# Attention edge layer of a graph network: sums in six PSUM banks, three small tiles in one bank, and the steps of three engines in another order

## The chip, the cores and the metric

The kernel runs on one core of a Trainium2 chip. Its time is the device time of one execution, in microseconds (us). Five engines work side by side, each through its own list of instructions: TensorE (PE, with its weight loads as PEld), VectorE (DVE), ScalarE (ACT), GpSimd (POOL) and SyncE (SP). They wait for one another by semaphores.

## The reference, cut to what matters

The program is a stack of four graph layers over 6250 nodes and 106250 edges, sorted by destination. The change touches the edge part of the second layer, a graph attention with eight heads of 32 features. For every edge from `src` to `dst`:

```
logits = leaky_relu(a_s[src] + a_d[dst], 0.2)          # 8 heads
m      = segment_max(logits, dst)
e      = exp(logits - m[dst])
den    = segment_sum(e, dst)
out    = segment_sum(e * h[src], dst) / den            # 8 x 32 features
```

`h` is a table of 256 features per node, `a_s` and `a_d` are two terms per node and head.

## The kernel before, in words

`edges_gat` (from line 1065) takes the edges in 832 tiles of 128. Four tiles are a batch (`GT` = 4), four batches a segment (`NB` = 4), so there are 52 segments (`ITERS`). Per tile GpSimd gathers 128 rows of 264 numbers, the features and the source terms of each edge, into a ring of three segments (`rows`, L1170). The sums of a tile go to a window of 128 nodes that begins at the tile's first destination: ScalarE writes a 0/1 selection matrix (`sel`, L1201 and L1208), TensorE multiplies it with the scaled rows into one PSUM bank (`psa`, three planes of 128 columns, `windows`, L1490), and VectorE adds the bank to the accumulator `acc` (`add`, L1390). Each addition waits until the one before is complete, since windows overlap.

The terms of the destinations are brought to the edges the other way: a transposed selection (`sel_t`, L1189 and L1194, two buffers) times the terms of the window (`win`, loaded by SyncE) gives `att_ps` (`expand`, L1476, products of eight columns).

Since `leaky_relu` rises monotonically, the largest logit of a node is that of its largest source term, so the maxima are taken over source terms. `values` (L1428) transposes the source terms into `val_ps`, VectorE scans them by destination within tiles (`tile_maxima`, L1303 to L1308), TensorE collects the ends of tiles (`tile_ends`, L1435), VectorE chains them over the segment (`carries`, L1316 to L1320), TensorE spreads them (`carry_lanes`, L1441), VectorE scans again (`maxima`, L1328 to L1339), and TensorE transposes back into `val_ps` (`edge_maxima`, L1446). Then VectorE forms logits and their difference (`logits_of`, L1346 to L1356), ScalarE the exponentials (`weights`, L1217 and L1219, one of them into the PSUM tile `w_ps`), and VectorE multiplies the gathered rows (`message`, L1364). Where a node goes over from one segment to the next, its sums so far are rescaled: `falls` (L1454, L1456), `shrink` on ScalarE (L1224, L1230), `spread` (L1463), and two small products on `acc` at the head of the first `add` (L1381, L1383), behind the load of 16 base addresses into registers (`bases_of`).

Three segments are in work at once. In a step of the loop, `c` is the segment whose destination terms are brought up, `m` (one behind) the one that gets its maxima and weights, `a` (two behind) the one whose sums are added. `in_turns` writes out four steps, then a loop whose body holds six, then the steps that drain. Each engine has its own list, written out by hand in its function `step`, and that order alone sets what stands behind what. GpSimd's list has no loop. Its gather of a batch waits until the sums of the same batch three segments earlier are done (`win_done`).

The eight PSUM banks of the stage: one each for `att_ps`, `psm` (the small products of the chain), `val_ps` and `w_ps`, four for `psa`, one for each tile of a batch.

Of the kernel before, what the change touches and what calls it, by code (L numbers as in the profile page):

```python
# [19 lines left out]
ALU = mybir.AluOpType  # L20
# [1044 lines left out]
def edges_gat(nc, dram, sh, acc):  # L1065
# [4 lines left out]
    SH = SEG * HEADS  # L1070
    with Phase(nc, "l1") as ph:
# [53 lines left out]
        added = S("added", GT)  # L1125
# [7 lines left out]
        with nc.Block() as block:  # L1133
# [43 lines left out]
            def _(act):  # L1177
# [61 lines left out]
                def step(at):  # L1239
                    c, m = at(0), at(1)  # L1240
                    if m:
                        copy_src(m)
                        copy_att(m)
                    for b in range(NB):
                        if c:
                            offset_t(c, b)
                        if m:
                            offset(m, b)
                        if c:
# [7 lines left out]
                in_turns(act, step, 1, ITERS)  # L1257

            @block.vector
            def _(dve):  # L1260
                regs = [dve.alloc_register(f"l1_base{t}") for t in range(SEG)]
# [105 lines left out]
                def bases_of(c):  # L1367
                    dve.load(regs, sh["dst_sb"][0:1, bass.ds(c.n * SEG, SEG)])
                    return [dve.snap(r, min_val=0, max_val=PAD_DST) for r in regs]

                def add(c, b, all_bases, rescale=False):

                    g = c.n * NB + b
                    bases = all_bases[b * GT:(b + 1) * GT]
                    if rescale and isinstance(c.n, int) and c.n == 0:
                        dve.wait_ge(acc_zero, 1)
                    if rescale:
                        dve.wait_ge(alpha_ps, c.n + 2)
                        dve.wait_ge(added, GT * (g + 1))
                        a = acc[:, 0:KH, bass.ds(bases[0], 1)]  # L1380
                        nc.vector.tensor_tensor(a, a, psm[:, spread_at:spread_at + KH].unsqueeze(2), ALU.mult)  # L1381
# [1616 lines left out]
```

## Time and profile before

| | |
|---|---|
| three runs | 5425.35, 5419.41, 5423.67 us; median 5423.67 us |
| profiled execution | 5419.15 us, span 5417.4 us |
| mean granted clock of TensorE | 0.892 of full speed |
| busy over the span | PE 4424.5 us (82%), DVE 3879.1 (72%), POOL 3395.0 (63%), ACT 2002.4 (37%) |
| the stage of the change | about 1725 to 2838 us from the start of the span |

The profile shows one execution. A row of a timeline is a run of instructions of one line: start, duration, engine, line, what it writes and reads, their count, and in brackets how long the engine stood idle before them and what ended that. The granted clock is 1.0 at 2.4 GHz and 0.5 at 1.2 GHz.

### The profile page before, as it was taken

What the parts mean: (1) busy time and instruction counts of PE and PEld (TensorE: products, weight loads), DVE (VectorE), ACT (ScalarE), POOL (GpSimd) and SP (SyncE); (2) the same over time, 40 slices, a digit from 0 to 9 for tenths busy, and PEclk for the clock granted to TensorE, in tenths of its full rate; (3) what the DMA queues carried; (4) which work ended last, traced back from release to release, by engine and by line L of the source; (5) the groups of instructions that cost most, each with busy time, mean ns of one, the idle gap of its engine ahead of it and who ended that gap; (6) DMA issues with size and microseconds to landing.
All of it is one profiled execution on the core that took longest, in us unless ns stands there. A gap on an engine that the chain in (4) does not pass through costs nothing. (4 is left out here: it accounts for less than half of the span.)

```text
span 5417.4 us, 106742 instructions
## 1 busy us (share of the span) xinstructions
PE 4424.5 (82%) x24965; PEld 3550.2 (66%) x24965; DVE 3879.1 (72%) x8460; ACT 2002.4 (37%) x3796; POOL 3395.0 (63%) x3492
## 2 busy tenths in 40 slices
PE   5999999999895888888886555556557899999693
PEld 4888888888675888888875555555555566666231
DVE  5999999999764878888878444444446677777673
ACT  3676667667425555556644200000003000000470
POOL 2777777777315776767740577777764777777273
PEclk8999999999997888988987777777777999999796
DMA  6333333333234555555535333333335111111243
GB/s 200 113 103 105 104 102 104 105 102 104 80 113 116 132 126 126 128 124 126 128 80 166 103 110 109 109 109 109 107 108 153 40 37 37 40 34 29 55 115 109
DMA packets 452024, 555.48 MB, mean 103 GB/s; under 512 B 213168, under 2 KB 322148, under 8 KB 451552
## 3 DMA queue, kind: packets, MB, share of 16 engines
q0 software_dynamic: 154128, 374.88, 25.5%
q1 hardware_dynamic: 290585, 172.07, 11.7%
q10 hardware_dynamic: 6840, 3.36, 0.3%
q8 instruction: 160, 2.62, 0.2%
q14 instruction: 311, 2.55, 0.1%
HBM read 497.40 MB, written 59.40 MB: 103 GB/s over the span
## 5 line engine op out<-in xcount | busy, mean ns | idle before, releaser
L507 POOL DMA_INDIRECT l_rows<-tmp_tab,l_idx x832 | 882.6, 1061 | 375.6 <-issue 252.9
L1170 POOL DMA_INDIRECT l_rows<-tmp_tab,src_sb x832 | 792.3, 952 | 324.5 <-issue 235.5
L1890 POOL DMA_INDIRECT l_rows<-tmp_tab,src_sb x812 | 767.7, 946 | 253.1 <-issue 238.1
L1976 PE MATMUL l_psa<-l_sel,l_rows 128*128 128x128 f32 x3248 | 576.0, 351 | 408.4 <-issue 214.6
L1976 PEld LDWEIGHTS l_psa<-l_sel,l_rows 128*128 128x128 f32 x3248 | 534.7, 258 | 449.7 <-issue 252.9
L2128 POOL DMA_INDIRECT l_rows<-tmp_tab,src_sb x695 | 656.7, 945 | 234.7 <-issue 202.2
L805 PE MATMUL l_psw<-l_fw,l_ssp 128*128 128x256 f32 x3328 | 763.1, 382 | 0.0
L1916 DVE TENSOR_TENSOR acc<-acc,l_psa 128x256 f32 x832 | 350.8, 422 | 536.5 <-PE l_psa L1976 449.0
L805 PEld LDWEIGHTS l_psw<-l_fw,l_ssp 128*128 128x128 f32 x3328 | 615.9, 190 | 154.1 <-issue 77.3
L2239 PE MATMUL l_found<-l_tabs,l_hot 128*128 128x384 f32 (+1 forms) x1872 | 651.1, 501 | 0.0
L1490 PE MATMUL l_psa<-l_sel,l_rows 128*128 128x128 f32 x3328 | 603.0, 310 | 56.4 <-DVE acc L1390 54.9
L1490 PEld LDWEIGHTS l_psa<-l_sel,l_rows 128*128 128x128 f32 x3328 | 509.2, 219 | 73.5 <-DVE acc L1390 61.5
L1390 DVE TENSOR_TENSOR acc<-acc,l_psa 128x384 f32 x832 | 460.3, 553 | 102.8 <-DVE acc L1383 9.6
L2239 PEld LDWEIGHTS l_found<-l_tabs,l_hot 128*128 128x128 f32 x1872 | 347.7, 191 | 251.8 <-issue 66.6
L818 PEld LDWEIGHTS l_psa<-l_sel,l_msg 128*128 128x128 f32 x3328 | 408.0, 192 | 15.2 <-issue 1.6
L818 PE MATMUL l_psa<-l_sel,l_msg 128*128 128x128 f32 x3328 | 411.9, 276 | 1.3 <-DVE acc L725 1.3
L656 ACT ACTIVATE l_mag<-l_psz,l_fb 128x512 f32<-128x512 f32 x416 | 261.6, 679 | 393.6 <-PE l_psz L792 393.6
L2325 ACT ACT_TABLE_LOAD x1 | 1.3, 1283 | 997.0 <-PEq L127 997.0
L1490 PE MATMUL l_psa<-l_sel,l_wx 128*128 128x128 f32 x1664 | 358.6, 301 | 0.0
L705 DVE TENSOR_TENSOR l_msg<-l_psw,l_fb 128x512 f32<-128x512 f32 x416 | 282.6, 680 | 88.5 <-issue 85.9
L725 DVE TENSOR_TENSOR acc<-acc,l_psa 128x256 f32 x832 | 339.6, 408 | 1.7 <-DVE acc L725 0.6
L2511 ACT ACT_TABLE_LOAD x1 | 1.3, 1283 | 902.3 <-PEq L147 902.3
(359 smaller groups left out, 7773.9 us busy)
## 6 DMA issues: line engine op xcount, KB each, us to landing
l_rows<-tmp_tab,src_sb POOLq DMA_INDIRECT x2339
l_edge<-in_edge_t SPq DMA_DIRECT2D x104, 256.0 KB
l_own<-tmp_tab SPq DMA_DIRECT2D x1280, 1.0 KB
l_own<-tmp_tab ACTq DMA_DIRECT2D x1280, 1.0 KB
l_own<-tmp_tab ACTq DMA_DIRECT2D x1280, 0.2 KB
l_own<-tmp_tab SPq DMA_DIRECT2D x1280, 0.2 KB
tmp_x<-n_X SPq DMA_DIRECT2D x39, 512.0 KB
n_X<-in_x SPq DMA_DIRECT2D x26, 512.0 KB
```

The source lines that it names most:

```text
L507: nc.gpsimd.indirect_dma_start(out=rows[r][:, t, :], out_offset=None, in_=table[:, :], in_offset=bass.IndirectOffsetOnAxis(ap=idx[q][:, j: ...
L725: nc.vector.tensor_tensor(a, a, psa[:, t * D:(t + 1) * D].rearrange("p (k r) -> p k r", k=KH), ALU.add).then_inc(added, 1)
L805: last = nc.tensor.matmul(psw[:, t * D:(t + 1) * D], ssp[b % 2][:, k, t * P:(t + 1) * P], fw2[:, k, :], start=(k == 0), stop=(k == KH - 1))
L818: last = nc.tensor.matmul(psa[:, t * D + k * P:t * D + (k + 1) * P], msg[b % 2][:, t, k * P:(k + 1) * P], sel[b][:, t, :], start=True, sto ...
L1170: nc.gpsimd.indirect_dma_start(out=rows[r][:, j, :], out_offset=None, in_=dram["tab1"][:, :], in_offset=bass.IndirectOffsetOnAxis(ap=sh["s ...
L1390: nc.vector.tensor_tensor(a, a, part, ALU.add).then_inc(added, 1)
L1490: last = nc.tensor.matmul(psa[:, col:col + P], left, sel[c.p][:, j, :], start=True, stop=True)
L1890: nc.gpsimd.indirect_dma_start(out=rows[g % ROWS][:, t, :], out_offset=None, in_=table[:, :], in_offset=bass.IndirectOffsetOnAxis(ap=sh["s ...
L1916: nc.vector.tensor_tensor(a, a, p, ALU.add).then_inc(added, 1)
L1976: last = nc.tensor.matmul(by_tile(g)[0:n, t, k * P:(k + 1) * P], left[:, f:f + n], sel[b][:, t, :], start=True, stop=True)
L2128: nc.gpsimd.indirect_dma_start(out=rows[g % ROWS][:, t, :], out_offset=None, in_=table[:, :], in_offset=bass.IndirectOffsetOnAxis(ap=sh["s ...
L2239: last = nc.tensor.matmul(found_of(n)[:, 0:SPANS[j] * H3].rearrange("p (h n) -> p h n", n=H3), hot[n % BUFS][:, j, :], tabs[:, j:j + (SPAN ...
```

## The change

- `psa` has six banks (`DEEP`), and tile after tile takes the next one (`bank_of`). A product waits until the bank's addition six tiles back is done, no longer four.
- `psm`, `val_ps` and `att_ps` become parts of one bank, `steps_ps`. Waits are added that keep engines apart there: the first two `expand` behind the tile maxima, the last two behind the carries, `copy_att` behind the spread, and the rescaling behind `values`.
- TensorE does `expand` two by two, and `falls` behind the third batch of sums.
- VectorE does the rescaling at the head of a step, and loads the base addresses one step earlier, ahead of the logits, into one of two sets of registers.
- ScalarE copies the destination terms before the source terms. The transposed selections of the first two batches are made one segment earlier, at the end of the step (`EARLY`), so its lag is two steps.

```
+    DEEP = 6
+    EARLY = 2
...
-        att_ps = ph.ps("att_ps", 512)[:, 0:SH]
-        psm = ph.ps("psm", 512)
-        val_ps, w_ps = ph.ps("val_ps", 512)[:, 0:SH], ph.ps("w_ps", 512)[:, 0:SH]
-        psa = ph.ps("psa", GT * 512)
+        steps_ps = ph.ps("steps_ps", 512)
+        psm, val_ps, att_ps = (steps_ps[:, i * SH:(i + 1) * SH] for i in range(3))
+        w_ps = ph.ps("w_ps", 512)[:, 0:SH]
+        psa = ph.ps("psa", DEEP * 512)
+        bank_of = lambda c, b, t: (c.r * SEG + b * GT + t) % DEEP * 512
```

ScalarE:

```
                 def copy_att(c):
                     act.wait_ge(exp_in, c.n * NB + 3 * NB)
                     act.wait_ge(logits, c.n + 1)
+                    act.wait_ge(alpha_ps, c.n + 1)
...
                 def step(at):
-                    c, m = at(0), at(1)
+                    n, c, m = at(0), at(1), at(2)
                     if m:
+                        copy_att(m)
                         copy_src(m)
-                        copy_att(m)
                     for b in range(NB):
-                        if c:
+                        if c and b >= EARLY:
                             offset_t(c, b)
...
+                    if n:
+                        for b in range(EARLY):
+                            offset_t(n, b)
+                            select_t(n, b)
```

VectorE:

```
+                def load_bases(c):
+                    dve.load(regs[c.p], sh["dst_sb"][0:1, bass.ds(c.n * SEG, SEG)])
...
+                def rescale(c, later):
...
+                    dve.wait_ge(alpha_ps, c.n + 2)
+                    if later:
+                        dve.wait_ge(val_done, later.n + 3)
+                    dve.wait_ge(added, c.n * SEG + DEEP)
+                    a = acc[:, 0:KH, bass.ds(base, 1)]
+                    nc.vector.tensor_tensor(a, a, psm[:, spread_at:spread_at + KH].unsqueeze(2), ALU.mult)
+                    a = acc[0:HEADS, KH, bass.ds(base, 1)]
+                    nc.vector.tensor_tensor(a, a, alpha[:, :], ALU.mult).then_inc(scaled, 1)
...
-                        dve.wait_ge(added, (g + 1) * GT + t)
+                        dve.wait_ge(added, g * GT + t + DEEP)
...
                 def step(at):
                     c, m, a = at(0), at(1), at(2)
+                    if a:
+                        rescale(a, m)
                     if m:
                         tile_maxima(m)
                     if a:
                         message(a, 1)
-                        bases = bases_of(a)
-                        add(a, 0, bases, True)
+                        add(a, 0)
...
                     if m:
+                        load_bases(m)
                         logits_of(m)
```

TensorE:

```
                 def step(at):
                     c, m, a = at(0), at(1), at(2)
+                    if m:
+                        pe.wait_ge(ends_done, m.n + 1)
                     if c:
                         expand(c, 0)
+                        expand(c, 1)
                     if m:
                         tile_ends(m)
                     if a:
                         windows(a, 1)
+                    if m:
+                        pe.wait_ge(carry_done, m.n + 2)
                     if c:
-                        expand(c, 1)
+                        expand(c, 2)
+                        expand(c, 3)
                     if m:
                         carry_lanes(m)
                     if a:
                         windows(a, 2)
-                    if c:
-                        expand(c, 2)
                     if m:
                         edge_maxima(m)
-                        falls(m)
                     if a:
                         windows(a, 3)
-                    if c:
-                        expand(c, 3)
                     if m:
+                        falls(m)
                         spread(m)
                     if c:
                         values(c)
                     if m:
                         windows(m, 0)
```

TensorE at the end of a segment's third batch of sums, before: the last tile of the second batch, a product of destination terms (`l_att_ps`), the transposed maxima (L1446), the falls, and the third batch.

```order
L1490 MATMUL l_psa<-l_sel,l_wx 128x128
L1476 MATMUL l_att_ps<-l_win,l_sel_t 128x8 x4
L1446 MATMUL l_val_ps<-ident,l_both 128x128
L1454 MATMUL l_psm<-ident,l_lrelu 8x1
L1456 MATMUL l_psm<-l_minus,l_lrelu 8x1
L1490 MATMUL l_psa<-l_sel,l_rows 128x128 x2
```

TensorE now, from the last tile of the third batch (L1509) on: the falls (L1473, L1475), the spread (L1482), the transposed source terms (L1447), and the first batch of the next segment.

```order
L1509 MATMUL l_psa<-l_sel,l_wx 128x128
L1473 MATMUL l_steps_ps<-ident,l_lrelu 8x1
L1475 MATMUL l_steps_ps<-l_minus,l_lrelu 8x1
L1482 MATMUL l_steps_ps<-l_alpha,l_feat_t 128x1 x2
L1447 MATMUL l_steps_ps<-ident,l_src_v 128x128
L1509 MATMUL l_psa<-l_sel,l_rows 128x128 x2
```

The falls have moved from ahead of the third batch to behind it, and the product of destination terms is no longer there.

VectorE at the head of a step in the loop, before: the scans (L1303 to L1308), a message (L1364), the load of the base addresses (L1368), and the rescaling (L1381, L1383).

```order
L1303 SCALAR_TENSOR_TENSOR l_scan<-l_pen,l_val_ps 128x128
L1304 SCALAR_TENSOR_TENSOR l_scan<-l_pen,l_val_ps 128x128
L1308 TENSOR_TENSOR l_ends<-l_tile_of,l_scan 128x32
L1364 TENSOR_TENSOR l_rows<-l_rows,l_w_ps 128x4x256
L1368 REGISTER_ALU
L1368 TENSOR_LOAD dst_sb
L1369 ISA x2
L1379 ISA
L1381 ISA
L1381 TENSOR_TENSOR acc<-acc,l_psm 128x2
L1383 ISA
L1383 TENSOR_TENSOR acc<-acc,l_alpha 8x1
```

And now, in the steps ahead of the loop (L1391 and L1393 are the rescaling, L1311 to L1316 the scans, L1372 the message):

```order
L1391 ISA
L1391 TENSOR_TENSOR acc<-acc,l_steps_ps 128x2
L1393 ISA
L1393 TENSOR_TENSOR acc<-acc,l_alpha 8x1
L1311 SCALAR_TENSOR_TENSOR l_scan<-l_pen,l_steps_ps 128x128
L1312 SCALAR_TENSOR_TENSOR l_scan<-l_pen,l_steps_ps 128x128
L1316 TENSOR_TENSOR l_ends<-l_tile_of,l_scan 128x32
L1372 TENSOR_TENSOR l_rows<-l_rows,l_w_ps 128x4x256
```

The load of the registers has left this place, and the rescaling stands ahead of the scans.

## Rows read from the trace of the kernel before

**Rows 1.** Windows, the stage: us, busy PE, PEld, DVE, ACT, POOL, clock, DMA, GB/s.
```profile
1725.00:2838.00 1113.00, 955.32 (x7314) 922.30 (x7314) 903.28 (x1960) 641.88 (x1726) 753.23 (x794) 0.90 0.50 122
```

**Rows 2.** Instructions of line 1381: count, min/median/max ns, first and last start.
```profile
L1381 DVE TENSOR_TENSOR acc<-acc,l_psm x52: 157/158/160, 1729.8 to 2824.0; 128x2 f32 x52
```

**Rows 3.** Waits in the stage, VectorE: us in total, times, longest us.
```profile
DVE acc L1381 <- issue: 32.5, 52, 0.9
DVE l_scan L1303 <- PE l_val_ps L1428: 29.8, 41, 1.4
DVE l_scan L1303 <- issue: 20.8, 9, 3.0
...
DVE acc L1390 <- PE l_psa L1490: 6.7, 12, 0.7
```

**Rows 4.** Waits in the stage, GpSimd.
```profile
POOL l_rows L1170 <- issue: 224.2, 736, 0.3
...
POOL l_rows L1170 <- PE l_psa L1490: 81.2, 58, 3.6
```

**Rows 5.** Timeline of VectorE in one segment.
```profile
2199.79 0.42 DVE L1303 TENSOR_TENSOR_SCAN l_scan<-l_pen,l_val_ps 128x128 f32<-128x128 f32 x1 [0.28 <-PE l_val_ps L1428]
...
2200.66 1.22 DVE L1364 TENSOR_TENSOR l_rows<-l_rows,l_w_ps 128x1024 f32<-128x1024 f32 x1
...
2212.68 0.28 DVE L1346 TENSOR_TENSOR l_logit<-l_src_v,l_att 128x128 f32<-128x128 f32 x1
...
2214.04 2.62 DVE L1390 TENSOR_TENSOR acc<-acc,l_psa 128x384 f32 x4
2216.57 1.22 DVE L1364 TENSOR_TENSOR l_rows<-l_rows,l_w_ps 128x1024 f32<-128x1024 f32 x1
...
2222.25 0.42 DVE L1303 TENSOR_TENSOR_SCAN l_scan<-l_pen,l_val_ps 128x128 f32<-128x128 f32 x1 [1.33 <-PE l_val_ps L1428]
```

**Rows 6.** Timeline of TensorE, the end of the same segment.
```profile
2213.74 0.19 PE L1454 MATMUL l_psm<-ident,l_lrelu 128*8 128x1 f32 x2 [1.70 <-DVE l_lrelu L1353]
...
2214.65 1.22 PE L1490 MATMUL l_psa<-l_sel,l_rows 128*128 128x128 f32 x4 [0.66 <-DVE acc L1390]
...
2219.93 1.30 PE L1476 MATMUL l_att_ps<-l_win,l_sel_t 128*128 128x8 f32 x8
...
2221.70 0.33 PE L1428 MATMUL l_val_ps<-ident,l_src_v 128*128 128x128 f32 x1
2221.86 0.61 PE L1490 MATMUL l_psa<-l_sel,l_rows 128*128 128x128 f32 x4
...
2224.54 0.96 PE L1476 MATMUL l_att_ps<-l_win,l_sel_t 128*128 128x8 f32 x8
...
2226.02 0.71 PE L1490 MATMUL l_psa<-l_sel,l_rows 128*128 128x128 f32 x4 [0.36 <-DVE acc L1390]
```

**Rows 7.** Windows by granted clock, columns as in rows 1.
```profile
2210.80:2213.80 3.00, 1.30 (x15) 1.10 (x13) 2.93 (x9) 0.00 (x0) 2.25 (x3) 1.00 0.52 133
2213.80:2220.60 6.80, 6.14 (x32) 6.04 (x33) 5.38 (x10) 1.08 (x5) 3.73 (x5) 0.50 0.52 115
2220.60:2237.70 17.10, 14.04 (x120) 13.44 (x121) 13.48 (x32) 12.59 (x34) 13.05 (x14) 1.00 0.51 131
...
2237.70:2241.10 3.40, 3.40 (x19) 3.40 (x18) 3.03 (x5) 0.00 (x0) 1.89 (x2) 0.50 0.52 109
```

**Rows 8.** Timelines of ScalarE and of the DMA queue of SyncE, the same segment.
```profile
2202.01 0.71 ACT L1189 ACTIVATE l_sel_t<-l_rel_b,l_minus 128x512 f32<-128x512 uint8 x1
...
2206.61 0.62 ACT L1194 ACTIVATE l_sel_t<-l_sel_t 128x512 f32<-128x512 f32 x1
...
2213.06 10.11 SPq L1147 DMA_DIRECT2D l_win<-tmp_att_tab  x16
```

**Rows 9.** Timelines of ScalarE and TensorE at a return of the loop.
```profile
2023.17 0.31 ACT L1236 ACTIVATE l_src_v<-l_rows 128x128 f32<-128x128 f32 x1 [3.29 <-issue]
...
2030.80 1.05 PE L1476 MATMUL l_att_ps<-l_win,l_sel_t 128*128 128x8 f32 x8 [2.49 <-ACT l_sel_t L1194]
```

More of the change, by code:

```diff
@@ L1124, in edges_gat @@
         win_done = S("win_done", RING * NB * GT)
-        added = S("added", GT)
+        added = S("added", DEEP)
         spare = [s[0:HEADS, :, :].rearrange("h t e -> h (t e)") for s in sel]
@@ L1248, in step @@
                             offset(m, b)
-                        if c:
+                        if c and b >= EARLY:
                             select_t(c, b)
@@ L1255, in step @@
                         shrink(m)
-                in_turns(act, step, 1, ITERS)
+                in_turns(act, step, 2, ITERS)
             @block.vector
             def _(dve):
-                regs = [dve.alloc_register(f"l1_base{t}") for t in range(SEG)]
+                regs = [[dve.alloc_register(f"l1_base{p}_{t}") for t in range(SEG)] for p in range(2)]
                 ch = Chain(dve, link_p)
@@ L1365, in message, with base_of, add @@
                                             ALU.mult).then_inc(msg_done, 1)
[L1367 to L1371, printed above, removed]
-                    g = c.n * NB + b
[L1374 to L1381, printed above, removed]
-                        a = acc[0:HEADS, KH, bass.ds(bases[0], 1)]
-                        nc.vector.tensor_tensor(a, a, alpha[:, :], ALU.mult).then_inc(scaled, 1)
+                def load_bases(c):
+                    dve.load(regs[c.p], sh["dst_sb"][0:1, bass.ds(c.n * SEG, SEG)])
+                def base_of(c, j):
+                    return dve.snap(regs[c.p][j], min_val=0, max_val=PAD_DST)
+                def rescale(c, later):
+                    if isinstance(c.n, int) and c.n == 0:
+                        dve.wait_ge(acc_zero, 1)
+                    base = base_of(c, 0)
+                    dve.wait_ge(alpha_ps, c.n + 2)
[6 more added lines that the diff above has]
+                    nc.vector.tensor_tensor(a, a, alpha[:, :], ALU.mult).then_inc(scaled, 1)
+                def add(c, b):
+                    g = c.n * NB + b
+                    bases = [base_of(c, b * GT + t) for t in range(GT)]
+                    if b == 0:
                         dve.wait_ge(scaled, c.n + 1)
@@ L1386, in add @@
                         dve.wait_ge(win_done, (g + RING * NB) * GT + t + 1)
-                        dve.wait_ge(added, (g + 1) * GT + t)
+                        dve.wait_ge(added, g * GT + t + DEEP)
                         a = acc[:, :, bass.ds(bases[t], P)]
-                        part = psa[:, t * 512:t * 512 + PLANES * P].rearrange("p (k c) -> p k c", c=P)
+                        at = bank_of(c, b, t)
+                        part = psa[:, at:at + PLANES * P].rearrange("p (k c) -> p k c", c=P)
                         nc.vector.tensor_tensor(a, a, part, ALU.add).then_inc(added, 1)
@@ L1403, in step @@
                         message(a, 2)
[L1404 removed]
+                        add(a, 1)
                     if m:
@@ L1494, in step @@
                     c, m, a = at(0), at(1), at(2)
+                    if m:
+                        pe.wait_ge(ends_done, m.n + 1)
                     if c:
                         expand(c, 0)
+                        expand(c, 1)
                     if m:
@@ L1500, in step @@
                         windows(a, 1)
+                    if m:
+                        pe.wait_ge(carry_done, m.n + 2)
                     if c:
-                        expand(c, 1)
+                        expand(c, 2)
+                        expand(c, 3)
                     if m:
@@ L1506, in step @@
                         windows(a, 2)
-                    if c:
-                        expand(c, 2)
                     if m:
                         edge_maxima(m)
-                        falls(m)
                     if a:
                         windows(a, 3)
-                    if c:
-                        expand(c, 3)
                     if m:
+                        falls(m)
                         spread(m)
```

7 lines of the change are left out of this document (3 added, 4 removed).

## The prediction

> **What bounds the kernel now.** The change lies in one stage, the edge loop of the attention layer, so I read the busy times of that stage first [rows 1]. In 1113 us none of the engines is busy all the time: TensorE 955 us, VectorE 903, GpSimd 753, ScalarE 642, at a mean granted clock of 0.90. The stage does 52 segments of 16 tiles; the rescaling instruction runs once in each, and its first and last start give (2824.0 - 1729.8) / 51 = 21.45 us for a segment [rows 2].
>
> Next the waits of VectorE [rows 3]. Per segment it stands idle 32.5 / 52 = 0.62 us before the rescaling (the 16 base addresses are loaded there), 29.8 / 52 = 0.57 for the transposed logits `val_ps`, 20.8 / 52 = 0.40 at the same line without a releaser, and 6.7 / 52 = 0.13 for sums of TensorE: together 1.73. What is left, 19.7 us, is VectorE's own pace. It is more than its busy time, 903 / 52 = 17.4, since each addition waits until the one before is complete (four in a row take 2.62 us [rows 5]). GpSimd comes next [rows 4]: a gather takes 753.2 / 794 = 0.95 us [rows 1] and the next is issued 224.2 / 736 = 0.30 later, so 16 need 20.1 us; it waits for TensorE 81.2 us in all. So VectorE and TensorE together set the pace, GpSimd is a floor 1.3 us below it, and the ring of three segments lets it run ahead.
>
> Then the timelines of one segment. On VectorE [rows 5] 12.9 us pass from the scan at 2199.79 to the logits at 2212.68, and 9.57 from there to the next scan, of which 1.33 is the wait for `val_ps`. On TensorE [rows 6] one sees why `val_ps` is late: it has nothing to do until the falls at 2213.74 (1.70 us), then waits 0.66 for a bank, and then a batch of four tiles takes 5.28 us (2214.65 to 2219.93) where the next one takes 2.68 (2221.86 to 2224.54). The clock rows say why [rows 7]: in the 3.0 us before 2213.80 TensorE was busy 1.30 us, and from there it was granted 1.2 GHz for 6.8 us. A lean stretch of about 1.5 us (product, tile ends and 0.36 idle, 2224.54 to 2226.02) lies inside 17 us at 2.4 GHz; shorter spells of 1.2 GHz last 3.4 us (2237.70).
>
> **The change part by part.** I count from the start of the logits (0) and speak of one segment in the middle of the loop.
>
> *Six banks and the order on TensorE.* The falls no longer stand ahead of the third batch, so that batch can start as soon as its messages are scaled, at about 0.1. Its first two tiles find free banks; the last two wait for the first two additions after the logits, which begin at 2214.04 - 2212.68 = 1.36 and take 0.66 each: 2.0 and 2.7. The batch ends at 2.7 + 0.67 = 3.4, not at 7.2. Falls, two small activations, the spread, the copies of the two logit terms and the transposes follow one another, with the 0.33 of the transposes about 2.3 us (an estimate from instructions of 0.15 to 0.3 us and as much between two engines, since their order is new): `val_ps` stands at 5.7 instead of 9.35.
>
> *VectorE.* Moving the load of the base addresses behind the third message takes away the 0.62: the load runs under a message of 1.2 us. If that cover fails, 0.62 stays. The rescaling goes to the head of the step, with the same two instructions, and waits for `val_ps`; everything of VectorE is queued behind it. VectorE comes there at about 7.8 (3.89 to the message at 2216.57, 1.2 for it, 2.62 for four additions), so 2.1 us cover that wait. Its own pace stays 19.7; I take 19.75.
>
> *The new waits of TensorE.* The products of the destination terms share a bank with the tiles that VectorE reads, so the first two batches of them now wait for the tile maxima: 7.8 + 0.5 for the rescaling (two instructions of 0.16 and their hand-over) + 0.9 for the scans (2199.79 to 2200.66) = 9.2. TensorE is done with the first batch of sums at 5.5 + 2.68 = 8.2 and idles 1.0 us. Behind the wait are both products, the tile ends and the next batch of sums. The second new wait, for the carries, comes at about 13.2 and TensorE gets there at 13.8: covered.
>
> *ScalarE.* It has two buffers for the transposed selections, so it can start the third one only when the first product is through (10.1), and it needs 5.2 us to finish the third and the fourth [rows 8]. The fourth product can start at 15.35, while TensorE is there at 14.7: 0.6 us idle. The path of a segment is then 9.2 + 0.9 + 5.25 + 0.9 (fourth product) + 0.4 (lanes, an estimate) + 2.68 + 0.5 (transposes and hand over) = 19.8, next to VectorE's 19.75. No DMA is moved in its queue. The loads of the windows are issued within 10.1 us from 2213.06 on [rows 8], which is 0.4 to 10.5 in my count; the products that read the batches come at 9.2, 10.1, 13.8 and 15.4, each some 2 us or more behind its last load.
>
> *The clock.* From 8.2 to 11.2 (1.0 idle, two products with eight columns, the tile ends) TensorE is lean for 3.0 us, like the stretch that lost the clock in the trace; the other lean stretches are about 2.1 us (3.4 to 5.5) and up to 2.8 (13.8 to 16.6), between the two cases that the rows show. A fall costs a batch at most 5.28 - 2.68 = 2.6 us; in the rows the short spells of 1.2 GHz are 3.4 us, worth half of it, 1.7. Of that, the 0.6 that TensorE would have waited for ScalarE are free: 1.1. I put it at six segments in ten, 0.65; the bounds are 0 and 2.6.
>
> *Ends of the loop.* The loop body holds six segments, so there are seven returns. At each, ScalarE stands 3.29 us and TensorE 2.49 [rows 9], VectorE up to 3.0, which makes most of its 0.40 per segment [rows 3]. Before, ScalarE's return ended ahead of a copy for which nothing was waiting. Now its lag is two, its return falls one segment earlier than those of the others, and `val_ps` waits for the copy behind it: 3.29 less the 2.1 of cover, 1.2 us at most, and more where the clock falls on top. TensorE's return now ends ahead of the products on its path: 2.5. I take 0.65 per segment in place of 0.40; bounds 0.4 and 1.0.
> The Trainium skill (Runtime: NRT & Kernel Launch, Instruction fetch mechanics) says that a taken branch to code outside the small instruction window stalls until it is fetched. The trace agrees with 2.5 to 3.3 us on three engines; the rule speaks against the change, since a stall that was hidden now lies on the path, but it gives no other sum than the rows.
>
> The sum: 19.8 + 0.65 + 0.65 = 21.1 against 21.45, 0.35 to 0.4 us in each of 52 segments, some 20 us. The profiled execution took 5419.15 us (span 5417.4); 5399 remains. The median of the three runs shown lies 4.5 us higher, so I predict 5403 us.
>
> **Rivals.**
> 1. *The clock holds* (no fall in the new lean stretches). For it: the stretch of 1.5 us lost nothing, and none of the new ones has a gap of 1.7 us with nothing in it. Against it: 3.0 us at 8.2. A segment then takes 19.8 + 0.4 = 20.2, next to GpSimd's 20.1: (21.45 - 20.2) x 52 = 65 us, 5359.
> 2. *No change*: the falls come as often as before, only elsewhere, in most segments at 8.2 or at 13.8 (there the full 1.7), and the returns take 1.0. 19.8 + 1.0 x 0.8 + 0.8 = 21.4: 5421. For it: in the trace every segment loses the clock once, and the total lean time of TensorE hardly changes, since its work is the same.
> 3. *Slower*, by one mechanism: the row falls, shrink, spread, copy, copy, transposes. It is serial over two engines with nothing else on TensorE, 2.1 us by my count. If the hand-overs take half a microsecond more, this stretch also loses the clock. Then the first batch of sums runs at 1.2 GHz from 5.5 to 10.8 instead of 8.2, the products start 1.6 late, and the fall at 8.2 is still there. In half of the segments this is +0.8 on average, on top of the forecast's 21.1: 21.9, +25 us, 5448. It decides from the point where `val_ps` comes later than about 6.5. For it: at present the copy of the source terms stands ahead of the other, and nothing waits for it. Against it: the whole row would have to take 3.3 us, with 1.2 us of work in it by the durations above.
> The Trainium skill (PSUM — Partial Sum Buffer, PSUM bank collisions raise a hardware error) asks that engines sharing a bank be ordered by semaphores for the bank, not for the address. That rule is why the added waits exist, and it speaks against putting three tiles in one bank. No run here shows a collision. With a bank for each the products could start at 8.2, 1.0 us sooner.
>
> That the change does not do what it says is not likely: the order of the instructions shows every move.
>
> **How the numbers follow.** Forecast 0.36, clock holds 0.20, no change 0.24, slower 0.20. About 11 us, 0.2%, is what a measurement can tell from none. Faster is the forecast and the first rival, 0.56; the same 0.24; slower 0.20. The forecast's own range is 5383 to 5423: 0.35 to 0.95 for the clock and 0.55 to 0.75 for the returns. The whole range reaches to the first rival and half way to the third: 5358 to 5436.
>
> **What would show it.** Right: the idle time ahead of the rescaling without a releaser goes; TensorE's wait for `l_lrelu` goes; its waits for additions (0.66 and 0.36 in the rows) go but for the last two tiles of a step; a new wait of TensorE before the products, for the tile maxima, of about 1 us a segment; 1.2 GHz behind that wait in most segments; GpSimd's wait for TensorE falls from 81 us to about 60. Wrong: a segment near 20.2 (the clock held), or long spells of 1.2 GHz that begin at the transposes (the third rival), or a wait of VectorE for `val_ps` above the 0.57 of today.

## The result and the profile after

The changed kernel takes 5492.71 us (median of four runs, 5486.15 to 5499.48) against 5421.87 before: 1.0132 of it, 95% interval 1.0116 to 1.0148. I had predicted 5403, and at most 5436. It is 71 us slower where I expected 19 us less.

Nearly all of the loss lies in the edge loop. Here are the windows of the stage in the changed kernel (columns as in [rows 1]); the second line is a stretch that lies within the stage in every kernel of this document:

```profile
1725.00:2910.00 1185.00, 1025.89 (x7292) 972.00 (x7293) 905.25 (x1960) 672.30 (x1730) 754.39 (x795) 0.86 0.47 114
...
1725.00:2770.00 1045.00, 905.59 (x6402) 858.60 (x6402) 790.98 (x1717) 599.95 (x1538) 689.22 (x727) 0.85 0.48 118
```

VectorE and GpSimd are busy as long as before (905 and 754 us), ScalarE 30 us longer and TensorE 71, at a mean granted clock of 0.86 in place of 0.90. The rescaling instruction (line 1391 now) gives the length of a segment:

```profile
L1391 DVE TENSOR_TENSOR acc<-acc,l_steps_ps x52: 157/158/160, 1734.2 to 2902.6; 128x2 f32 x52
```

(2902.6 - 1734.2) / 51 = 22.91 us against 21.45 [rows 2]; 1.46 x 51 = 74 us. The two profiled executions lie 80 us apart (5499.48 and 5419.15); another 4.4 of that pass before the first rescaling (1734.2 against 1729.8). The waits of the stage:

```profile
POOL l_rows L1173 <- PE l_psa L1509: 174.3, 107, 5.8
ACT l_sel_t L1192 <- PE l_steps_ps L1495: 133.3, 71, 5.5
...
DVE l_lanes L1336 <- PE l_steps_ps L1460: 63.6, 51, 5.3
DVE l_logit L1354 <- PE l_steps_ps L1465: 51.2, 51, 2.9
...
PE l_steps_ps L1495 <- DVE l_ends L1316: 24.0, 22, 2.4
DVE acc L1391 <- issue: 22.9, 7, 3.5
...
ACT l_att L1217 <- issue: 18.4, 7, 2.8
PE l_steps_ps L1495 <- ACT l_sel_t L1197: 16.9, 28, 0.6
...
PE l_steps_ps L1473 <- DVE l_lrelu L1361: 1.8, 1, 1.8
```

What the change was to remove is gone: VectorE stands ahead of the rescaling without a releaser only at seven returns of the loop (22.9 us), not in 52 segments [rows 3], and TensorE waits for `l_lrelu` once. But VectorE now waits for TensorE in the middle of nearly every segment, 63.6 us for the lanes and 51.2 for the transposed maxima ahead of the logits. Together these are 2.2 us a segment; before, the same two waits were 0.4 and 4.9 us in the whole stage:

```profile
DVE l_logit L1346 <- PE l_val_ps L1446: 4.9, 6, 1.1
...
DVE l_lanes L1328 <- PE l_psm L1441: 0.4, 1, 0.4
```

ScalarE waits 133 us for the products that free its two `sel_t` buffers. TensorE has become the engine that is late. A segment on TensorE without a return, one of the longer ones (22.7 us from the rescaling at 2216.84 on), and the start of the logits on VectorE ahead of it:

```profile
2208.59 0.27 PE L1465 MATMUL l_steps_ps<-ident,l_both 128*128 128x128 f32 x1
...
2211.04 0.71 PE L1509 MATMUL l_psa<-l_sel,l_rows 128*128 128x128 f32 x4 [0.84 <-DVE acc L1407]
...
2212.59 0.20 PE L1473 MATMUL l_steps_ps<-ident,l_lrelu 128*8 128x1 f32 x2
...
2214.59 0.33 PE L1447 MATMUL l_steps_ps<-ident,l_src_v 128*128 128x128 f32 x1 [0.67 <-ACT l_src_v L1240]
...
2218.39 1.92 PE L1495 MATMUL l_steps_ps<-l_win,l_sel_t 128*128 128x8 f32 x16 [0.58 <-DVE l_ends L1316]
...
2222.26 1.06 PE L1509 MATMUL l_psa<-l_sel,l_rows 128*128 128x128 f32 x4
...
2224.81 1.85 PE L1495 MATMUL l_steps_ps<-l_win,l_sel_t 128*128 128x8 f32 x16
2226.59 0.40 PE L1460 MATMUL l_steps_ps<-l_chain,l_head_t 8*128 8x32 f32 x2
...
2229.79 1.06 PE L1509 MATMUL l_psa<-l_sel,l_rows 128*128 128x128 f32 x4
```
```profile
2208.90 0.29 DVE L1354 TENSOR_TENSOR l_logit<-l_src_v,l_att 128x128 f32<-128x128 f32 x1 [1.86 <-PE l_steps_ps L1465]
```

The row from the falls to the transposes is as I counted it (2212.59 to 2214.92, 2.3 us), and the transposes end 6.0 us after the start of the logits at 2208.90 (forecast: 5.7). What differs is the clock. Windows cut where the granted clock changes, as in [rows 7]: the same stretch, and then one with a return of ScalarE's loop.

```profile
2207.70:2221.40 13.70, 11.13 (x93) 10.25 (x93) 10.86 (x24) 6.89 (x22) 9.53 (x10) 1.00 0.55 119
2221.40:2224.80 3.40, 3.40 (x18) 3.40 (x17) 2.98 (x8) 3.40 (x9) 1.91 (x2) 0.50 0.53 143
2224.80:2228.20 3.40, 3.40 (x31) 3.34 (x30) 2.14 (x6) 2.75 (x5) 2.34 (x3) 1.00 0.22 66
2228.20:2231.60 3.40, 3.40 (x18) 3.40 (x18) 1.62 (x4) 0.26 (x1) 1.50 (x3) 0.50 0.58 158
2296.50:2303.30 6.80, 3.77 (x32) 3.27 (x31) 5.90 (x13) 0.85 (x4) 5.23 (x6) 1.00 0.47 99
2303.30:2310.10 6.80, 6.00 (x28) 5.90 (x29) 4.86 (x12) 4.17 (x12) 2.36 (x3) 0.50 0.46 119
...
2317.00:2323.80 6.80, 6.80 (x32) 6.71 (x33) 2.87 (x7) 2.11 (x4) 2.44 (x4) 0.50 0.38 96
```

In this segment 1.2 GHz comes twice, behind the products of 2218.39 and behind those of 2224.81, and each time a batch of sums that VectorE will wait for takes longer. Other segments without a return lose the clock once, at the transposes, in the first batch of sums, and keep it behind the products; these take 20.2 to 21.4 us. One of them, 21.1 us from the rescaling at 2260.60 on:

```profile
2258.43 0.33 PE L1447 MATMUL l_steps_ps<-ident,l_src_v 128*128 128x128 f32 x1 [0.75 <-ACT l_src_v L1240]
```
```profile
2258.90:2262.30 3.40, 3.40 (x17) 3.40 (x17) 2.90 (x9) 3.07 (x9) 2.61 (x3) 0.50 0.50 110
2262.30:2286.20 23.90, 20.97 (x176) 19.63 (x175) 19.96 (x43) 15.00 (x40) 17.32 (x19) 1.00 0.54 129
```

At the return it is twice 6.8 us. The timelines of ScalarE, TensorE and VectorE there:

```profile
2303.48 0.28 ACT L1217 ACTIVATE l_att<-l_steps_ps 128x128 f32<-128x128 f32 x1 [2.53 <-issue]
```
```profile
2304.10 0.47 PE L1447 MATMUL l_steps_ps<-ident,l_src_v 128*128 128x128 f32 x1 [2.50 <-ACT l_src_v L1240]
2304.39 1.22 PE L1509 MATMUL l_psa<-l_sel,l_rows 128*128 128x128 f32 x4
...
2309.66 2.07 PE L1495 MATMUL l_steps_ps<-l_win,l_sel_t 128*128 128x8 f32 x16
```
```profile
2304.80 0.16 DVE L1391 TENSOR_TENSOR acc<-acc,l_steps_ps 128x2 f32 x1 [0.43 <-PE l_steps_ps L1447]
...
2305.93 0.19 DVE L1316 TENSOR_TENSOR l_ends<-l_tile_of,l_scan 128x32 f32<-128x32 f32 x1
...
2323.58 0.35 DVE L1354 TENSOR_TENSOR l_logit<-l_src_v,l_att 128x128 f32<-128x128 f32 x1 [2.88 <-PE l_steps_ps L1465]
...
2334.43 0.16 DVE L1391 TENSOR_TENSOR acc<-acc,l_steps_ps 128x2 f32 x1 [2.99 <-issue]
```

VectorE loses only 0.43 us directly at ScalarE's return; yet this segment takes 2334.43 - 2304.80 = 29.6 us, with 2.99 of VectorE's own return at its end. Three of the seven returns look like this one; at the other four two segments in a row are long, 26.1 to 26.9 us and 24.4.

### The profile page after: what moved, and what is told of

It reads as the page before. It is cut to its first block and busy times, and to the rows that moved or that the text cites. A ratio compares the mean times of both kernels' runs of the same rounds, so it can differ in the third digit from the quotient of the medians.

```text
span 5497.7 us, 106802 instructions
## 1 busy us (share of the span) xinstructions
PE 4489.1 (82%) x24965; PEld 3592.4 (65%) x24965; DVE 3885.0 (71%) x8460; ACT 2033.0 (37%) x3796; POOL 3401.5 (62%) x3492
## 5 line engine op out<-in xcount | busy, mean ns | idle before, releaser
L1997 PE MATMUL l_psa<-l_sel,l_rows 128*128 128x128 f32 x3248 | 568.0, 347 | 419.5 <-issue 233.4
L1997 PEld LDWEIGHTS l_psa<-l_sel,l_rows 128*128 128x128 f32 x3248 | 527.4, 255 | 459.9 <-issue 265.2
L1509 PE MATMUL l_psa<-l_sel,l_rows 128*128 128x128 f32 x3328 | 635.4, 322 | 39.8 <-DVE acc L1407 32.7
L1509 PEld LDWEIGHTS l_psa<-l_sel,l_rows 128*128 128x128 f32 x3328 | 537.2, 230 | 68.9 <-DVE acc L1407 42.6
L1509 PE MATMUL l_psa<-l_sel,l_wx 128*128 128x128 f32 x1664 | 376.1, 314 | 0.0
```

The costliest lines, as they stand in the source:

```text
L1509: last = nc.tensor.matmul(psa[:, col:col + P], left, sel[c.p][:, j, :], start=True, stop=True)
L1997: last = nc.tensor.matmul(by_tile(g)[0:n, t, k * P:(k + 1) * P], left[:, f:f + n], sel[b][:, t, :], start=True, stop=True)
```

## The experiments

The theories were: A, the clock alone (lean stretches of TensorE); C, the added waits, of the shared bank and of ScalarE's two buffers; D, the returns of the loops. The runs were made in several groups, and the median of the kernel before lay between 5415 and 5427 us in them; so I compare ratios to it, and turn their differences into time with 5422 us. The segment lengths are worked out as above, from the first and last start of the rescaling instruction; they belong to the one profiled execution, which took 5442 us for "before, falls late" and 5498 for "TensorE written out", 9 and 15 us above the medians.

| kernel | median us | ratio to before, 95% | us a segment |
|---|---|---|---|
| before | 5422 | 1 | 21.45 |
| changed | 5492.71 | 1.0132 (1.0116 to 1.0148) | 22.91 |
| before, falls late | 5433.07 | 1.0019 (1.0008 to 1.0029) | 21.84 |
| before, load early | 5398.97 | 0.9962 (0.9947 to 0.9976) | 21.04 |
| changed, lean stretches filled | 5518.72 | 1.0186 (1.0169 to 1.0203) | 23.18 |
| changed, all written out | 5418.28 | 0.9995 (0.9985 to 1.0005) | 21.40 |
| before, all written out | 5383.35 | 0.9933 (0.9916 to 0.9949) | 20.81 |
| changed, ScalarE written out | 5478.01 | 1.0105 (1.0089 to 1.0122) | 22.47 |
| changed, TensorE written out | 5482.97 | 1.0113 (1.0096 to 1.0130) | 22.90 |
| changed, VectorE written out | 5475.58 | 1.0100 (1.0083 to 1.0117) | 22.54 |
| changed, written out, own bank | 5387.12 | 0.9950 (0.9933 to 0.9966) | 20.74 |
| changed, written out, third buffer | 5378.47 | 0.9935 (0.9919 to 0.9952) | 20.53 |
| the same, and own bank | 5377.25 | 0.9911 (0.9894 to 0.9927) | 20.54 |
| changed, ScalarE's loop aligned | 5471.61 | 1.0101 (1.0084 to 1.0118) | 22.58 |
| changed, third buffer | 5458.78 | 1.0058 (1.0042 to 1.0075) | 22.12 |
| changed, third buffer, aligned | 5421.99 | 0.9993 (0.9983 to 1.0002) | 21.41 |
| before, load early, written out | 5370.11 | 0.9917 (0.9900 to 0.9933) | 20.52 |

**Parts of the change alone, on the kernel before.** First the falls behind the third batch, then the load ahead of the logits.

```diff
                         edge_maxima(m)
-                        falls(m)
...
                         expand(c, 3)
                     if m:
+                        falls(m)
                         spread(m)
```

> The kernel before with one edit: TensorE's falls stand behind the third batch of sums and the fourth product, as in the change; four banks stay, nothing else moves. Theory A (the changed kernel loses its time to the clock of TensorE, which falls in two lean stretches of a segment instead of one): the third batch still waits for the first addition behind the logits, since there are four banks, so TensorE is as lean there as before; the falls, ScalarE's two small steps and the spread now follow one another ahead of the transposes, up to 0.9 us more: 0 to +40 us, 5422 to 5462. Rival B (the clock plays no part; the falls held TensorE for 1.70 us a segment and only that was the stall): at least -30 us.

```diff
                     if m:
+                        load_bases(m)
                         logits_of(m)
```

> The kernel before with one edit: the 16 base addresses are loaded ahead of the logits into one of two register sets, as in the change. VectorE's idle 0.62 us ahead of the rescaling should go in every theory. If VectorE were the bound in each segment: -32 us. Since the wait for val_ps (0.57 us a segment) takes over part of it, I expect -10 to -25 us, 5397 to 5412. If the load is not hidden under the message at its new place: no change.

The load early gives 0.0038 x 5422 = 21 us, which is 0.4 us a segment of the 0.62 I counted. The falls late cost 10 us, within the bounds of 0 to 40 that theory A gave; the rival's -30 is out. Neither explains a loss of 71.

**The lean stretches filled (theory A).** The changed kernel, with products of the identity that nobody reads, ahead of the wait for the tile maxima and between the third and the fourth product.

```diff
+                    if m and a:
+                        fill(a, 1, 5)
                     if m:
                         pe.wait_ge(ends_done, m.n + 1)
...
                         expand(c, 2)
+                        if a:
+                            fill(a, 2, 3)
                         expand(c, 3)
```

> The changed kernel with products that nothing reads: five 128x128 products of the identity ahead of TensorE's wait for the tile maxima, and three between the third and the fourth product of destination terms, each into a bank that the next batch overwrites. Theory A (clock): with the lean stretches filled the clock stays at 2.4 GHz through most of a segment, the ordinary segments go from 21 to 23 us to about 20.3, the returns stay: 5400 to 5440, 50 to 90 us faster than the changed kernel, though TensorE does more. Rival C (the added waits for the shared bank alone lengthen the path): no gain, 5490 or up to 20 us slower, as the added products stand on TensorE's path.

The windows of this kernel in the common stretch:

```profile
1725.00:2770.00 1045.00, 930.11 (x7041) 886.25 (x7041) 784.89 (x1699) 595.62 (x1530) 680.77 (x719) 0.90 0.49 118
```

The clock is back at 0.90, as before the change, and the kernel is 0.0054 x 5422 = 29 us slower still: 5518.72 us. That is in neither theory's range (A: 5400 to 5440, C: at most 5510). The fillers lie on TensorE's path themselves, so this does not acquit the clock; it shows that a mean clock of 0.90 does not bring the time back. Nine segments of this kernel touch no spell of 1.2 GHz. They take 20.4 to 20.9 us, fillers included; nearly all others between returns take 21.9 to 24.4. What is left of the spells goes with the longer segments.

**The loops written out (theory D).** The same edit in the changed kernel and in the one before, and for one engine at a time.

```diff
-                in_turns(act, step, 2, ITERS)
+                unrolled_turns(act, step, 2, ITERS)
...
+def unrolled_turns(eng, step, lag, count):
+    for s in range(count + lag):
+        step(lambda j: Turn(s - j) if 0 <= s - j < count else None)
```

> The changed kernel with the loops of ScalarE, VectorE and TensorE in this stage written out, so that there are no returns. Theory D (the returns of the loop cost more in the changed kernel: two segments of every six take 24.4 to 29.7 us): all segments take 21 to 23 us, 50 to 60 us faster than the changed kernel, 5430 to 5445. Rival: the returns cost what they cost before (0.40 us a segment), and the long segments come from elsewhere: some 20 us faster, 5470.

> The kernel before, with the loops of ScalarE, VectorE and TensorE over the 52 segments written out, so that no engine jumps back in this stage. It sizes what the returns cost before the change. Theory D (the change makes a return dearer: 1.5 us a segment after it, by the run of the changed kernel written out, against 0.4 before it, which is what the rows of VectorE show as idle without a releaser): 5421 - 0.4 x 51 = about 5400 us, range 5388 to 5412. Rival (a return was as dear before, and the loss of the changed kernel lies in its ordinary segments): 5421 - 1.5 x 51 = about 5345 us, range 5330 to 5365.

> The changed kernel with ScalarE's loop of the stage written out; VectorE and TensorE still jump back every six segments. Theory D1 (the return of ScalarE, which the change puts one segment ahead of the others and right ahead of the copies for which the transposes wait, is the dear one: segments of 26 to 30 us): most of the 74 us come back, 5430 to 5450 us. Rival D2 (the returns of VectorE and TensorE cost as much as ScalarE's): about half comes back, 5455 us. Rival D3 (any return drops the clock and ScalarE's was only the first to come): hardly anything, 5480 us or more.

> The changed kernel with TensorE's loop of the stage written out; ScalarE and VectorE still jump back. My prediction put TensorE's return on the path (2.5 us ahead of the products): if that is so, 7 x 2.5 = 17 us or more come back, 5465 to 5476 us. Rival (VectorE's return, 3.0 to 3.4 us at the same place, covers that of TensorE, which then waits for VectorE anyway): no more than 5 us, 5487 to 5493.

> The changed kernel with VectorE's loop of the stage written out; ScalarE and TensorE still jump back. If VectorE's return (3.0 to 3.4 us ahead of the rescaling, with the tile maxima and the products of TensorE behind it) is the dear one: 7 x 3 = 21 us or more come back, 5460 to 5472 us. Rival (TensorE's own return stands at the same place and is as long): no more than 7 us, 5485 to 5493.

Without returns the changed kernel is 0.0137 x 5422 = 74 us shorter, more than theory D expected, and the one before 0.0067 x 5422 = 36, which lies between theory D's 20 and its rival's 75. A return costs 74 / 7 = 10.6 us after the change and 5.2 before. So the returns make 38 us of the loss; the other 34 (0.9995 - 0.9933) stay in the ordinary segments. Per segment that is 36 / 51 = 0.7 us before and 1.45 after. One engine alone gives back little: 15 us for ScalarE, 10 for TensorE, 17 for VectorE. None of the three reaches what its first theory asked for (5430 to 5450, 5465 to 5476, 5460 to 5472), and with intervals of some 9 us on either side for each kernel the 10 can't be told from nothing. Their sum, 42, is not the 74; my reading is that what one engine no longer loses, it waits for at the others.

**The added waits, in the written-out kernel (theory C).** First the destination terms in a bank of their own, which takes away the waits for the tile maxima and for the carries, and the one of ScalarE's copy, and leaves five banks for sums; then a third buffer for the transposed selections; then both.

```diff
-    DEEP = 6
+    DEEP = 5
...
+        att_ps = ph.ps("att_ps", 512)[:, 0:SH]
...
-                        pe.wait_ge(ends_done, m.n + 1)
...
-                        pe.wait_ge(carry_done, m.n + 2)
```

> The changed kernel with its loops written out (5418 us), and the destination terms in a bank of their own: five banks of sums in place of six, and without the two waits that TensorE got ahead of its products (for the tile maxima and for the carries) and without the one of ScalarE's copy. Of its segments a third take 22.9 us (two spells of 1.2 GHz), the others 20.8 (one spell). Theory A (the idle time at the added wait, 0.5 to 1.4 us, just after the row of small steps, is where the clock is lost the second time): the second spell goes, 20.8 in all segments, about 5388 us (5380 to 5400). Rival (TensorE waits as long at its next step, and the clock is lost there): no gain, 5410 to 5425.

```diff
-        sel_t = [ph.sb(f"sel_t{i}", [P, RUN]) for i in range(2)]
+        sel_t = [ph.sb(f"sel_t{i}", [P, RUN]) for i in range(3)]
...
-                    act.wait_ge(exp_in, g + 3 + NB)
+                    act.wait_ge(exp_in, g + 2 + NB)
```

> The changed kernel with its loops written out (5418 us), and three buffers for the transposed selections in place of two, so that ScalarE makes the third and the fourth one product earlier. It takes away the 0.6 us that TensorE stands ahead of the fourth product. If the stretch of products, this wait and the lanes is what loses the clock the second time: 5385 to 5400 us. Rival (TensorE only comes 0.6 us earlier to its next wait, for the additions and for the tile maxima): 5412 to 5422 us.

> The changed kernel with its loops written out, three buffers for the transposed selections and the destination terms in a bank of their own (five banks of sums, without the two added waits of TensorE). Apart, these two edits gave 40 and 31 us on 5418. Theory (both take away the same second fall of the clock, and GpSimd's 20.1 us a segment is the next bound): nothing more than the third buffer alone, 5370 to 5382 us. Rival (the added waits cost TensorE idle time of their own): 5345 to 5365 us.

The third buffer alone takes 0.0060 x 5422 = 33 us, the own bank 24, both together 46. All three lie in the ranges of their first theories by the ratio (5387, 5395, 5374). The waits of the written-out kernel with two buffers, and then with three:

```profile
ACT l_sel_t L1197 <- PE l_steps_ps L1500: 85.0, 56, 2.0
...
DVE l_logit L1359 <- PE l_steps_ps L1470: 32.8, 46, 1.9
...
PE l_steps_ps L1500 <- ACT l_sel_t L1202: 23.3, 38, 0.9
...
PE l_steps_ps L1500 <- DVE l_ends L1321: 13.1, 13, 1.3
```
```profile
DVE l_logit L1359 <- PE l_steps_ps L1470: 9.6, 8, 1.4
...
PE l_steps_ps L1500 <- ACT l_sel_t L1202: 0.9, 1, 0.9
```

With two buffers TensorE stands 0.6 us ahead of the fourth product (23.3 / 38); with three it does so once, VectorE's wait for the logits falls from 32.8 to 9.6, and TensorE's wait for the tile maxima, 13 times about 1 us, is gone as well. Those 13 waits lie in the long segments, one in each: by the starts of the rescaling, 14 of 51 (the first one among them, without such a wait) took 22.9 to 23.2 us with two buffers, the others 20.4 to 21.2. The clock divides them the same way. In all 37 of the others 1.2 GHz begins at the transposes, for 3.4 us, and TensorE doesn't wait for the tile maxima; in the 13 it does wait, and 1.2 GHz comes behind the products and again behind the lanes. In windows cut at the clock, a segment with three buffers:

```profile
2206.90:2210.30 3.40, 3.40 (x19) 3.40 (x18) 2.72 (x8) 3.34 (x10) 2.49 (x4) 0.51 0.47 114
2210.30:2227.40 17.10, 15.28 (x130) 14.43 (x130) 14.87 (x32) 10.11 (x27) 12.88 (x14) 1.00 0.57 140
```

There still is a spell of 1.2 GHz in every segment but the first, but now it is the cheap one: in the first batch of sums behind the transposes, where TensorE would else wait for the tile maxima. There it costs next to nothing: most segments take 20.2 to 20.6 us, close to GpSimd's 20.1. Six have a second spell, behind the lanes, and take 21.7. Whether the own bank adds something to the third buffer stays open: 0.9911 and 0.9935 have intervals that overlap, and the segments are equal (20.54 and 20.53).

**Where ScalarE's return falls.** ScalarE's loop is begun after five segments and not after four, so that it jumps back in the segment in which VectorE and TensorE do (and six times, no longer seven); alone, and with the third buffer (loops kept in both). The third buffer with the loops as they are goes between.

```diff
-                in_turns(act, step, 2, ITERS)
+                in_turns(act, step, 2, ITERS, 5)
...
-    peel = count % TURN
+    peel = count % TURN if peel is None else peel
```

> The changed kernel with its loops, ScalarE's loop begun one segment later (five segments ahead of the loop in place of four, seven turns in place of eight), so that ScalarE jumps back in the segment in which VectorE and TensorE do. Theory D4 (the returns cost 11 us instead of 5.5 because ScalarE's falls one segment earlier than the other two, so that a turn has two stalls on the path and the clock falls at each): 5 us for each of seven returns come back, about 5455 us (5445 to 5470). Rival (a return on the path is dear by its length, in whichever segment): 5480 us or more.

> The changed kernel with its loops as they are, and three buffers for the transposed selections in place of two: the one edit that took 40 us off the written-out kernel. Theory F1 (ordinary segments and returns are two separate losses): the ordinary segments get 0.8 us shorter and the seven returns still cost 74 us: 5492 - 40 = 5452 us (5442 to 5462). Rival F2 (the returns cost 11 us each, in place of 5.5, because ScalarE, with two buffers, can't catch up after a stall and TensorE waits for its third and fourth selection in the next segments as well): the returns get as cheap as before the change, 5378 + 38 = about 5416 us (5405 to 5430).

> The changed kernel with three buffers for the transposed selections, and ScalarE's loop begun one segment later, so that it jumps back in the segment in which the others do. If the third buffer leaves the returns as dear as they are (F1): 5452 - 21 = about 5431 us. If the third buffer makes them cheap (F2): 5395 to 5416 us, no more than 10 us under the run with the third buffer alone.

The third buffer takes 40 us with the loops too (1.0132 to 1.0058), and leaves the returns as dear: F1 held, F2 fell. Aligned, the kernel is 17 us shorter with two buffers (of the 35 expected, between the theory and its rival) and 35 us with three, more than F1's 21 and than the 10 that F2 allowed; that is the time before the change (0.9993). With three buffers a return costs (1.0058 - 0.9935) x 5422 / 7 = 9.5 us apart and (0.9993 - 0.9935) x 5422 / 7 = 4.5 aligned; with two, 10.6 and (1.0101 - 0.9995) x 5422 / 7 = 8.2. The two stalls of one turn, on ScalarE and on VectorE, in the changed kernel and then in the aligned one with three buffers:

```profile
2027.44 0.28 ACT L1217 ACTIVATE l_att<-l_steps_ps 128x128 f32<-128x128 f32 x1 [2.66 <-issue]
```
```profile
2055.53 0.16 DVE L1391 TENSOR_TENSOR acc<-acc,l_steps_ps 128x2 f32 x1 [3.35 <-issue]
```
```profile
2027.40 0.28 ACT L1218 ACTIVATE l_att<-l_steps_ps 128x128 f32<-128x128 f32 x1 [2.70 <-issue]
```
```profile
2031.03 0.16 DVE L1392 TENSOR_TENSOR acc<-acc,l_steps_ps 128x2 f32 x1 [2.89 <-issue]
```

They are about as long as they were, but 3.6 us apart in place of 28: the engines stand still together. In the kernel before they also lay close, 5.1 us apart: ScalarE's in [rows 9] at 2023.17, and this one of VectorE.

```profile
2028.25 0.42 DVE L1303 TENSOR_TENSOR_SCAN l_scan<-l_pen,l_val_ps 128x128 f32<-128x128 f32 x1 [2.91 <-issue]
```

**A version that beats both.** The kernel before, with the early load and the loops written out.

> The kernel before with two things only: the base addresses loaded ahead of the logits (two sets of registers, as the change does it), and the three loops of the stage written out. Apart they gave 22 and 38 us. If they add up: 5422 - 60 = about 5362 us. Rival (GpSimd, 16 gathers at 0.95 + 0.30 us = 20.1 us a segment and a few waits, becomes the bound: the written-out kernel stood at 20.81 a segment already): 0.4 us a segment at most on top of the 38, 5365 to 5378 us.

5370.11 us, 0.9917 of the time before. That is the rival's range. By the ratio it is 45 us, where 21 and 36 stand alone; the missing 12 are no more than the three intervals leave open. At 20.52 us a segment the rival's floor, GpSimd, is near. The changed kernel without loops and with a third buffer comes to the same (0.9935, and 0.9911 with the own bank; the intervals overlap), so no run shows a gain of six banks, of the order on TensorE or of the early selections over the early load alone. None of these three was tried by itself.

## Why the prediction was wrong

**The step that failed most is "Ends of the loop".** I put the returns at 0.65 us a segment, 1.0 at most, for 0.40 before. They cost 74 / 51 = 1.45 in the changed kernel and 0.7 in the one before. I saw that ScalarE's return moves a segment ahead, and priced it by what VectorE would lose, 3.29 less 2.1 of cover, 1.2 at most. VectorE lost less (0.43 us at 2304.80), but the stall went through TensorE. TensorE stood 2.50 us ahead of the transposes, was granted 1.2 GHz from 2303.30 on, while it stood, for 6.8 us, and came to the products 3.5 us late (2309.66, while the tile maxima stood at 2306.1). I wrote "more where the clock falls on top" and gave it no number. Nor did I ask how far apart the stalls of one turn lie: 5 us before, 28 after. With three buffers the aligned run gives 35 us back. With two it gives 17, and ScalarE's loop written out 15, so the distance alone does not carry the 38 us; how the returns and the two buffers hang together stays open.

**"ScalarE" is the second.** I counted 0.6 us ahead of the fourth product, and it is 0.6. I added it to a path and left the clock out of it: the thin stretch third product, wait, fourth product, lanes came out as "between the two cases that the rows show", so it got no fall in the forecast. One buffer more is worth 33 to 40 us by the medians and 0.87 x 51 = 44 by the two traces without loops, where the wait is 23 us in all: the 14 long segments become one, and six of 21.7 us.

**"The clock"** put one fall behind the first products in six of ten segments, and none into the row from the falls to the transposes. Without loops it is the other way in 37 of 51 segments: the fall begins at the transposes and the products keep the clock. In 13 it comes behind the products, as I said, and again behind the lanes; such a segment takes 2.1 us more. Nor is the time at 1.2 GHz the measure of its cost: without loops, the kernel with the own bank has a mean granted clock of 0.93 and takes 20.74 us a segment, and the one with the third buffer has 0.90 and takes 20.53. In the common stretch, in this order:

```profile
1725.00:2770.00 1045.00, 915.83 (x7136) 872.68 (x7136) 876.58 (x1914) 657.41 (x1713) 752.04 (x794) 0.93 0.53 129
```
```profile
1725.00:2770.00 1045.00, 943.18 (x7185) 900.61 (x7186) 878.91 (x1928) 665.72 (x1727) 754.26 (x796) 0.90 0.52 129
```

The sum I had for the ordinary segments, 19.8 + 0.65 = 20.45, is 20.53 with the third buffer and 21.40 without; that 20.53 comes so close is luck, since its spells are not where I put them. The error of the whole sum, 22.91 - 21.1 = 1.8 us, is thus about half returns (1.45 for 0.65) and half ordinary segments (21.40 for 20.45).

**What held.** The idle time at the load goes (21 us alone); the wait for `l_lrelu` goes; the transposes end 6.0 us behind the start of the logits; the new wait for the tile maxima is about 1.1 us (24.0 / 22), though only in 22 segments, since in most of the others TensorE comes late from a first batch at 1.2 GHz. GpSimd's wait for TensorE did not fall to 60 us; it rose to 174. My rival for slower named the right sign, and the row where the clock falls in most segments, but not the reason or the price: the row took the 2.3 us I gave it, not 3.3, and lost the clock all the same. By itself that fall comes in the short segments; it turns dear, 6.8 us long, where ScalarE's return stands in the row. The Trainium skill (Runtime: NRT & Kernel Launch, Instruction fetch mechanics) says that a taken branch out of the instruction window stalls; the written-out runs agree that returns cost time, 36 and 74 us for seven, but no run shows that the fetch is the reason. I had named the rule as speaking against the change, and then let it give "no other sum than the rows".

## What to carry to other kernels

A stall is priced on every engine that stands behind it, and through the clock of TensorE, not on the bounding engine alone. When a change shifts the lag of one engine's loop, look at which segment its return now falls in: a turn of three engines cost 4.5 to 5.2 us here with the stalls close together, and 9.5 to 10.6 with ScalarE's a segment ahead; with two buffers aligning them alone left 8.2. A wait of half a microsecond in a thin stretch of TensorE can be worth more than its length; a buffer more behind it is the cheap test.

## What the runs showed of the hardware

At the returns of these long loop bodies ScalarE and VectorE stood 2.5 to 3.5 us in the changed kernel (18.4 and 22.9 us in seven returns). Written out for 52 segments, the same code is free of that on VectorE, where no idle time without a releaser is over 0.3 us; ScalarE, which is not the late engine, still has nine of up to 2.8 us, 15 in all.

A spell of 1.2 GHz of 3.4 us cost from next to nothing (three buffers: 20.2 us a segment with one at the transposes) to 1.4 us (21.7 with a second one behind the lanes); two in one segment with two buffers cost 2.1 more than one at the transposes. At three of seven returns TensorE was granted 1.2 GHz twice for 6.8 us in one segment, and such a segment took 29.6 to 29.7 us, where those between returns take 20.2 to 23.2.
